# Order of two matmuls within a unit of an adaLN attention and mixture-of-experts layer: the routing-weight spread and the down projection

### What is the reference?

```python
h = _layernorm(x) * (1 + ca) + sa
x = x + ga * attn_ref(h)          # linear attention, then x + f2(gelu(f1(layer_norm(x))))
h = _layernorm(x) * (1 + cb) + sb
x = x + gb * ffn_ref(h)
# ffn_ref
scores = sigmoid(xf @ gate_w.T)   # comb: weights of the 4 chosen experts, else 0
h1 = einsum('td,eid->tei', xf, w1)
h3 = einsum('td,eid->tei', xf, w3)
h = silu(h1) * h3
y = einsum('tei,edi,te->td', h, w2, comb)
z = (silu(xf @ ws1.T) * (xf @ ws3.T)) @ ws2.T
return y + z
```

### What does the change do?

In every slot with a unit, except the one that holds the GELU layer (slot 6 while `s` is present), `c_comb(c, n)` is issued behind `c_down(c, n - 2, s)`. With this it also stands behind what lies between the two places: the third transposes in slot 11, the gate matmuls in slot 12, and in slot 5 the q/k projections and the second transposes. In the slots of the shared expert the down projection stood ahead already. The instructions, their operands and their waits are unchanged.

```diff
                     if s is not None and n == 7:
                         a_y2T(s, 0)
                         a_y2T(s, 1)
-                    if c is not None and 1 <= n < 2 * ALLU and not mlp:
-                        c_comb(c, n)
                     if s is not None and n == 11:
                         a_transpose3(s, 0)
                         a_transpose3(s, 1)
@@
                         a_scores(None, p, 1)
                     if c is not None and n >= 2 and not shared and not mlp:
                         c_down(c, n - 2, s)
+                    if c is not None and 1 <= n < 2 * ALLU and not mlp:
+                        c_comb(c, n)
                     if s is not None and 1 <= n < TILES:
                         a_sums(s, n)
```

### Where does the old version spend its time?

How to read it: one execution, slowest core, us unless ns; L and a number is a source line. 1 busy time by engine, 2 the same in 40 slices (tenths; PEclk the granted TensorE clock), 3 DMA queues, 4 the chain that set the end, 5 groups by cost and what they waited for, 6 DMA issues and landing times.

```text
span 754.3 us, 10529 instructions
## 1 busy us (share of the span) xinstructions
PE 648.3 (86%) x2952; PEld 457.9 (61%) x2952; DVE 523.9 (69%) x1533; ACT 395.9 (52%) x697; POOL 380.5 (50%) x373
## 2 busy tenths in 40 slices
PE   4567758898898889898898889898898999799996
PEld 2445446665675566666675566666675666567674
DVE  6995266739983798738983788738982797468553
ACT  2513633666457735665457735665447643564453
POOL 3714143367545655466545655366545443534553
PEclk9655956999999999999999999999999999999998
DMA  7200010000030003000030003000020002000100
GB/s 243 57 0 1 28 57 0 1 1 1 15 97 0 0 14 97 0 0 14 0 97 0 0 14 97 0 0 14 0 70 1 1 15 71 0 1 15 42 9 20
DMA packets 29627, 20.65 MB, mean 27 GB/s; under 512 B 2144, under 2 KB 27680, under 8 KB 29600
## 3 DMA queue, kind: packets, MB, share of 16 engines
q1 hardware_dynamic: 29600, 20.33, 8.5%
HBM read 11.93 MB, written 4.19 MB: 21 GB/s over the span
## 4 chain that ended last, share of the span: by engine, by line
PE 35%; DVE 23%; issue 19%; POOL 12%; ACT 9%; DMA 1%; DVEq 1%; POOLq 0%; SPq 0%; ACTq 0%
PE psR L419 7%; DVE un L898 6%; POOL hid_l L819 5%; ACT u L596 3%; PE psA L302 3%; PE psR L331 2%; PE psA L304 2%; PE psA L303 2%; PE psB L302 2%; PE psB L304 2%; PE psB L303 2%; DVE gu L1074 2%; POOL rstd_x L780 2%; PE psY L302 2%; DVE st_h L887 1%
## 5 line engine op out<-in xcount | busy, mean ns | idle before, releaser
L819 POOL TENSOR_TENSOR hid_l<-hid,hid_h 128x512 fp32r<-128x512 f32 x144 | 186.1, 1293 | 264.7 <-ACT hid_h L681 264.1
L1074 DVE TENSOR_TENSOR gu<-psB,g 128x512 f32<-128x512 f32 x128 | 87.7, 685 | 133.5 <-ACT g L674 119.6
L674 ACT ACTIVATE g<-psA 128x512 f32<-128x512 f32 x128 | 75.6, 591 | 102.0 <-PE psA L304 101.5
L681 ACT ACTIVATE hid_h<-hid 128x512 fp32r<-128x512 f32 x144 | 90.2, 626 | 67.8 <-DVE hid L1083 61.1
L1083 DVE TENSOR_TENSOR hid<-psC,gu 128x512 f32<-128x512 f32 x128 | 87.8, 686 | 8.8 <-PE psC L477 6.5
L302 PE MATMUL psY<-hid_h,w_h 128*128 128x512 f32 x144 | 64.1, 445 | 8.8 <-POOL hid_l L819 8.3
L477 PE MATMUL psC<-combT,sel 128*128 128x512 f32 x128 | 58.3, 456 | 14.0 <-DVE hid L1083 11.0
L419 PE MATMUL psR<-gf,f 128*128 128x512 f32 x128 | 63.8, 591 | 0.0
L302 PE MATMUL psA<-h_h,w_h 128*128 128x512 f32 x128 | 62.7, 490 | 0.0
L303 PE MATMUL psY<-hid_h,w_l 128*128 128x512 f32 x144 | 57.7, 401 | 0.0
L304 PE MATMUL psY<-hid_l,w_h 128*128 128x512 f32 x144 | 57.5, 399 | 0.0
(11 more groups left out here) (210 smaller groups left out, 1491.7 us busy)
## 6 DMA issues: line engine op xcount, KB each, us to landing
xa<-in_x SPq DMA_DIRECT2D x16, 256.0 KB, 3.3
xb<-in_x SPq DMA_DIRECT2D x16, 256.0 KB, 4.0
Xo<-X SPq DMA_DIRECT2D x8, 512.0 KB, 3.1
out<-o SPq DMA_DIRECT2D x16, 256.0 KB, 2.3
X<-in_w1T SPq DMA_DIRECT2D x1, 512.0 KB, 5.4
Xo<-in_w3T SPq DMA_DIRECT2D x1, 512.0 KB, 6.2
h2T<-in_w2T SPq DMA_DIRECT2D x1, 512.0 KB, 6.2
y<-in_sel SPq DMA_DIRECT2D x1, 512.0 KB, 6.3
```

Source lines behind the costliest of these rows:

```text
L674: act.activation(g[:, n % 2, :], psA[:, :], ACT.Silu).then_inc(silu_done, 1)
L681: act.activation(hid_h[rows, n % 3, :], hid[rows, n % 3, :], ACT.Copy).then_inc(hid_hi, 1)
L819: pool.tensor_tensor(hid_l[:, n % 3, :], hid[:, n % 3, :], hid_h[:, n % 3, :].bitcast(F32), ALU.subtract).then_inc(hid_lo, 1)
L1074: dve.tensor_tensor(gu[:, n % 2, :], psB[:, :], g[:, n % 2, :], ALU.mult).then_inc(gu_ready, 1)
```

### How fast was the old version?

| | |
|---|---|
| median of 3 runs | 755.87 us (754.77 to 756.59) |
| the profiled execution | 756.06 us |
| its span in the profile | 754.3 us |
| PE busy | 648.3 us (86%), 2952 matmuls |
| DVE busy | 523.9 us (69%) |
| ACT busy | 395.9 us (52%) |
| POOL busy | 380.5 us (50%) |
| chain that ended last | PE 35%, DVE 23%, issue 19%, POOL 12%, ACT 9% |
| mean granted TensorE clock | 0.934 of full speed |

### Faster or slower?

Slower: a run takes 2.1% more time than it did.

| | before | changed |
|---|---|---|
| median | 756.23 us (754.77 to 756.74) | 771.35 us (770.42 to 772.48) |
| span of the profiled execution | 754.3 us | 769.1 us |
| PE busy | 648.3 us | 651.8 us |
| DVE busy | 523.9 us | 517.9 us |
| mean granted TensorE clock | 0.934 | 0.933 |

The medians lie 15.1 us apart; the ratio taken over the runs is 1.021 (95% interval 1.0196 to 1.0224). In the runs made later beside the experiments the kernel before had medians of 756.08 and 755.62 us.

The account below looks back on a forecast made before the run. TensorE and VectorE were taken to set the pace in turns, VectorE in the routing slots. Slot losses less gains came to about 1.2 us in each of seven steps, 8 us in all, giving 764 us, range 755.5 to 773.

Parts of the forecast that it names:

- VectorE's later work would be held up behind a late `hid`: The price: hid waits for the spread where it used to be done long before, and VectorE's later work stands behind hid.
- Slot 5, forecast to lose 0.5 to 1.3 us a step: GELU layer's first matmul starts at about 402.5 instead of 400.66; most of 1.9 us absorbed, 0.5 to 1.3 us lost.
- Slot 7, forecast to lose 0.2 us a step: hid and the update of X come one down projection (0.7 us) later, of which 0.2 us is counted.
- Slot 11, forecast to lose 0.5 to 0.9 us a step: qT, kT and the next unit's products shift 2.6 us; VectorE's idle time absorbs most, 0.5 to 0.9 us left before routing.
- gains of 0.4 us a step in the other slots: Slots other than 5, 7 and 11: TensorE fills waits for the spread's bank, gaining 0.4 us a step.
- 1.2 us a step in seven steps: Sum of losses and gains: about 1.2 us lost in each of seven steps with both kinds of work, 8 us in all.

### Why the change cost twice what was forecast

**The measured outcome and its main cause.** The kernel became 15.1 us slower (ratio 1.021, 1.0196 to 1.0224). The main cause is slot 5, where each step's GELU layer is made ready. Behind the down projection and the transposes, the spread is the last thing TensorE does before the layer. VectorE's product `hid` has to wait for it, and the splitting of the layer's input, `u2T`, stands behind `hid` in VectorE's program although it needs nothing from it. The layer's first matmul then comes 4.41 instead of 2.48 us after the start of the transposes. Two runs show this from opposite sides: with the spread put back in slot 5 alone the kernel took 761.93 us, and with TensorE's new order kept and only VectorE's `hid` placed behind the splitting it took 761.76 us. Either gives back 9.4 to 9.6 of the 15.1 us. The second cause is slot 7, where the update of `X` stands behind `hid` in the same way: with it put back too the kernel took 757.86 us, another 4.1 us. All the other slots cost 1.8 us. The stretches in which TensorE ran at half clock in slot 5 are part of slot 5's loss, about 1.5 us for each of three of them.

**That VectorE's later work would be held up behind a late `hid`: right.** The forecast named this for slots 5, 7 and 11, and VectorE's idle time before `hid` went from 6.5 to 55.7 us. The Trainium skill says in "PSUM — Partial Sum Buffer", section "Engine vs sequencer instructions", that VectorE's queue is strictly first in, first out, and that TensorE's matmuls start and complete in program order; the run that changed only VectorE's order, 9.6 us faster than the changed kernel, agrees as to VectorE.

**Slot 5, forecast to lose 0.5 to 1.3 us a step: mis-sized; this is the step that failed.** It lost 1.5 us a step on average. At full clock and in steps 1 to 6 the mechanism was right and the size within the range, at its low end: the first matmul came 1.9 us later, the table load that ScalarE does at that point hid most of it, and 0.57 us was lost (12.08 instead of 11.51 us between the table loads of GELU and SiLU). Two things were missing from the sum.
- In steps 1, 3 and 6 of the profiled execution TensorE ran part of slot 5 at 1.2 GHz. The chain through the spread was then 1.4 to 1.5 us longer, and the step lost 2.1 us instead of 0.57. Before, such stretches fell around slot 11 in steps 3, 4 and 5, where they cost little: a step with one took 85.0 us from one end of routing to the next, a step without 84.56 us. The forecast had no term for the clock.
- In step 7, the last with both kinds of work, no q/k exponentials stand ahead of the GELU and ScalarE loads its table early: the GELU waited 0.93 us for TensorE behind the load before the change and 3.10 us after it. The delay had nothing to hide behind, and 2.17 us was lost. TensorE is at half clock for part of this slot in both kernels, behind a wait of 4.0 and 4.3 us, so what step 7 loses at full clock is not known. The forecast took one middle step seven times.

Together the time between the two table loads grew by 10.3 us over the seven steps, where the forecast's upper bound, 7 x 1.3 us, gives 9.1 and its middle about 6.

**Slot 7, forecast to lose 0.2 us a step by a later update of `X`: mis-sized.** `X` came 0.5 us later in steps 1 to 5 and 0.7 us in steps 6 and 7, and nearly all of it was lost: putting the slot back gave 0.4 us in a step at full clock and 0.7 us in steps 6 and 7. The runs give 4.1 us, 0.6 us a step.

**Slot 11, forecast to lose 0.5 to 0.9 us a step because `hid` comes 2.6 us later: too large, from a row read at half clock.** The forecast read 432.43 and 434.49 us in a step whose slot 11 TensorE ran partly at half clock. The row itself shows it: the matmul at 434.49 us took 0.63 us, where one at full clock takes 0.39 to 0.40. At full clock `hid` starts 2.13 us behind the start of the transposes in the changed kernel (441.21 - 439.08). Before the change it was 0.58 us in the step that was read (432.43 - 431.85) and also 0.58 us in step 2, which is at full clock (262.87 - 262.29), so it comes 1.6 us later and not 2.6, and most of that is absorbed. With slots 5 and 7 back in the old order a step at full clock took 84.8 us against 84.56, slot 11 and everything else included, and the whole kernel was 1.8 us slower than before. In that kernel's step 4 the slot did run at half clock. `hid` waited 3.05 instead of 1.59 us, and the step took 86.3 us.

**Forecast gains of 0.4 us a step in the other slots, where TensorE no longer waits before the spread: none.** TensorE's waits for VectorE before the spread did fall, from 11.0 to 4.1 us. They came back as waits for `hid_l` (8.3 to 14.2 us), because the down projection now comes sooner and GpSimd's 1.3 us subtraction isn't finished, and as others. From the end of routing to slot 5, steps 2 to 7 lost and won under 0.15 us. With slots 5 and 7 in the old order a step without half clock still took 84.8 us against 84.56.

**At full clock the sum was nearly right, by errors that cancel.** From one end of routing to the next, step 4 of the changed kernel, which has no half-clock stretch, took 85.80 us; before the change such a step took 84.56 us, so the new order alone cost 1.24 us a step. With slot 5 put back it was 85.2 us and with slot 7 too 84.8 us, so 0.6 us is slot 5, 0.4 us slot 7 and 0.25 us the rest. The forecast was 1.2 us a step in seven steps. Its own terms, taken at their middles (0.9 + 0.7 + 0.2 - 0.4), add up to 1.4 us a step and 9.8 us in all, and not to 1.2 and 8; that the full-clock step came out at 1.24 us is luck in part. What it lacked is the half clock and the last two steps, which lost 3.2 and 3.3 us. Step 6 has one of the half-clock stretches; in the kernel with the extra, unused spread it had none and lost 1.5 us.

**What stays open.** What decides in which slot the half-clock stretches fall wasn't settled. I took TensorE's wait before the transposes of slot 5 (1.90 instead of 1.64 us) for the cause. An extra, unused spread that brought it back to 1.67 us did clear slot 5 of them in steps 1 to 6, but they turned up around slot 11 and, for about 10 us, in step 7, and the time was 770.72 us. With only slot 5 moved the wait was 1.87 us and no stretch fell in slot 5 of steps 1 to 6. In the three kernels with a wait of 1.90 us, three, one and none of these six steps had one there, and in the four with 1.63 to 1.68 us none of 24 had. So the wait's length by itself doesn't decide it, and the share of the clock in the 15.1 us can't be given as one number. An estimate for the profiled executions is 4 us: 1.5 us for each of three stretches in slot 5, less 0.6 us because the stretches around slot 11 fell from three to two.

**Slot 5's spread crossed two things, the transposes and the down projection, and the second made the loss.** With the spread behind the transposes but ahead of the down projection, which is 0.7 us of work, the kernel took 763.57 us, 7.8 us less than the changed kernel. The GELU layer's first matmul was then 1.2 us late, and all of that was hidden in the steps at full clock (85.2 us a step, as with the slot put back); of 1.9 us, 0.57 was not. The 7.8 us is no clean measure of the down projection, since the half-clock stretches fell in other places as well.

### What carries over to other kernels?

Filling one engine's wait by moving a short producer behind a longer piece of work pays only if nobody needs the producer soon: follow its consumer, and then everything that stands behind the consumer in that engine's own order, to the next place where the first engine waits. If a delay is to be hidden by a piece of work of another engine, check in every kind of step (first, middle, last) that this work is there, and add what the delay becomes at half clock. Look at the granted clock of every row that a forecast is worked out from, too: a row read at half clock made slot 11's delay 2.6 us instead of 1.6. Where two independent pieces stand in one queue, putting the urgent one first takes away the dependence on such moves: in the changed kernel's slot 5 that alone was worth 9.6 us. It wasn't tried in the kernel before the change, or in slot 7.

### What did the runs show of the hardware?

- TensorE's granted clock dropped to half (1.2 GHz) for about 3.4 us (in the changed kernel 2 us at 0.50, and 1.4 us of the next 2 us, whose mean is 0.65). It did so around the end of waits of 1.9 us (slot 5) and 2.2 to 2.5 us (slot 11) in which TensorE did nothing, in some steps and not in others of the same kernel, and in step 7 of all eight traces around the end of a wait of 4.0 to 4.3 us. In step 7 of two of the kernels it lasted about 10 us, across a second wait of 1.5 us (0.50 from 650 to 658 us and 0.59 in the next 2 us), and the stretch between the table loads took 16.6 us instead of 12.8. In the changed kernel the same two waits, 4.3 and 1.5 us, left it at 3.4 us.
- A stretch of the same length at half clock had different prices. In slot 5 of the changed kernel, where TensorE, VectorE and TensorE again follow each other with no slack, it cost 1.6 us (13.6 against 12.1 us). Around slot 11 it cost about 0.4 us in the kernel before (85.0 against 84.56 us for a step). With slot 11 in the new order it cost 0.3 to 0.4 us in six steps of the traces, where it began 0.35 us or more behind the start of the slot's transposes, and 1.35 to 1.6 us in six others, where it began ahead of that start or at most 0.1 us behind it (86.3 against 84.8 us for a step). In the old order the earliest began 0.13 us behind it, so whether the order or the moment makes it dear is open.
- ScalarE's table load took 1.28 us each time and started as soon as the function before it ended, without waiting for the matmul that the next function needs: in slot 5 of the changed kernel it started at 408.35 and the GELU's first matmul at 408.88. The Trainium skill has 1283 ns for the load itself in "ScalarE: Activation LUTs", section "What ACT_TABLE_LOAD costs", and the trace agrees. So a table load can hide a late producer: here it hid all of a delay of 1.2 us, and of 1.9 us all but 0.57.
